# A soft mixture of experts inside an eight-core kernel: four groups of logits kept in SBUF, maximum chain and first expert moved, fewer dummy products

### What is the reference?

```python
x = _layernorm(x, norm_g, norm_b)
se = _layernorm(slot_embeds, slot_g, slot_b) * scale
logits = jnp.einsum('bnd,esd->bnes', x, se)
dispatch = jax.nn.softmax(logits, axis=1)                 # over the tokens
combine = jax.nn.softmax(logits.reshape(B, N, -1), -1)    # over the 1024 slots
slots = jnp.einsum('bnd,bnes->besd', x, dispatch)
gate = jax.nn.gelu(jnp.einsum('besd,edf->besf', slots, Wg) + bg, approximate=False)
up = jnp.einsum('besd,edf->besf', slots, Wu) + bu
eout = jnp.einsum('besf,efo->beso', gate * up, Wd) + bd
return jnp.einsum('bns,bso->bno', combine, eout.reshape(B, -1, D))
```

### What was edited?

1. Logits of groups 0 to 3 are copied from their banks into `CTT` (SBUF) by VectorE instead of being computed again later; the running maximum takes them from there, by three additional operations in steps of groups 2 to 4. The maximum is added to them by VectorE, and all eight exponentials read SBUF. TensorE loses 4 double products of logits and the 4 small ones that added the maximum.
2. The turn of `MXS` stands one step earlier in TensorE's order, the reduction and split of it one step earlier in VectorE's, ahead of that step's other work; three copies in the split are written as maxima of a value with itself; the turn back and its copy stand one step earlier relative to the pipeline's old numbering too.
3. Groups are taken in the order 4, 5, 6, 7, 0, 1, 2, 3, two per step; the experts' first step (`M2E`) is step 26 instead of 29.
4. The first expert's Gelu and up products go to banks 2 and 3 (used until then for turning and slots) and wait for those alone; the later ones alternate between (0, 1) and (4, 5).
5. Dummy products ahead of the transposes: 4 instead of 9 before `m2`, 5 instead of 9 before `m3`.

```diff
@@ -90,7 +90,7 @@
     up_ps=4 * E1, dn_ps=4 * E1, t=E1, acc=E1 - 1, y_ps=1, done=1)
 per("m2", xpt=1, lt_ps=8, ex=8, rz=8, ed=8, pd_ps=8, pd=8, sl_ps=8, sl=8,
     gu_ps=2 * E2, gelu=2 * E2, ht=2 * E2, high=8 + 2 * E2, low=8 + 2 * E2, dn_ps=E2, eo=E2, es_ps=8, es=8,
-    mx=8, turn_ps=2, less=7, nmt=2, l_ps=5, ctt=8, cm_ps=8, done=1)
+    mx=8, turn_ps=2, less=11, nmt=2, l_ps=1, ctt=8, cm_ps=8, done=1)
 per("m3", xx=1, xpt=3, ds_ps=1, top=7, oh_ps=1, oht=1, mk_ps=E3, xm=E3, up_ps=2 * E3,
     silu=2 * E3, sg=2 * E3, hm=2 * E3, high=2 * E3, low=2 * E3, dn_ps=2 * E3, yt=1, y_ps=1, out=1, stored=1)
 
@@ -124,9 +124,9 @@
 
 M3LAG = 3
 M1N = 11 + 4 * (E1 + 1) + 2
-M2X = 17
+M2X = 16
 M2C = M2X + 4
-M2E = M2C + 8
+M2E = M2C + 6
 M2N = M2E + 3 * (E2 + 3) + 2
 M3N = 11 + 4 * E3 + 2 * M3LAG + 1
 
@@ -291,7 +291,7 @@
         ED = [ma(4128 + 512 * i, 512, NB, N) for i in range(4)] + [AN]
         PD = [AQT, aa(4096, 512, NB, N)]
         GL = [m.rearrange("p (j n) -> p j n", j=2) for m in (ma(4128, 512), AN[:, :, :].rearrange("p b n -> p (b n)"))]
-        GU = ((4, 5), (0, 1))
+        GU = ((2, 3),) + ((0, 1), (4, 5)) * (E2 // 2)
         HT = [m.rearrange("p (j n) -> p j n", j=2) for m in (ma(6688, 512), ANT[:, :, :].rearrange("p b n -> p (b n)"))]
         HTS = [ma(4640 + 512 * i, 512).bitcast(F16).rearrange("p (j a n) -> p j a n", j=2, a=2) for i in range(2)]
         EO = [ma(5664 + 512 * i, 512, NB, 2 * SL2) for i in range(2)]
@@ -387,7 +387,7 @@
 
         LOGITS, TURNED, SLOTS = (0, 1, 4, 7), 2, (3, 6)
 
-        OVER_SLOTS = (6, 7, 4, 5, 2, 3, 0, 1)
+        OVER_SLOTS = (4, 5, 6, 7, 0, 1, 2, 3)
         KEY_BANKS = dict(a2=(5, 4, 5, 4), a3=(5, 4, 5, 4))
         block = ctx.enter_context(nc.Block())
 
@@ -764,7 +764,7 @@
                         after("gu_ps", 2 * e + j + 1)
                         if e >= 2:
                             after("ht", 2 * (e - 2) + j + 1)
-                        act.activation(GL[e % 2][:, j, :], bank(GU[e % 2][j], 0, 256), ACT.Gelu, scale=1.0 / WS,
+                        act.activation(GL[e % 2][:, j, :], bank(GU[e][j], 0, 256), ACT.Gelu, scale=1.0 / WS,
                                        bias=vec("bgu", 2 * e + j)).then_inc(sem["m2_gelu"], 1)
                     if 2 <= e <= E2 + 1 and j == 0:
                         f = e - 2
@@ -801,21 +801,20 @@
                     if j == 0 and 0 <= k < 8:
                         after("sl", k + 1)
                         act.activation(SLS[:, 2 * k:2 * k + 2, 0, :], SLT[k % 2], ACT.Copy).then_inc(sem["m2_high"], 1)
-                    if s == M2X + 3:
+                    if s == M2X + 2:
                         after("turn_ps", 2)
                         copy(NMT[0:2, 0:T], bank(5, 0, T, 2), "m2_nmt")
 
-                    if 0 <= s - M2C < 8:
-                        k = OVER_SLOTS[s - M2C]
-                        if s == M2C:
+                    i, j = divmod(s - M2C, 2)
+                    if j == 0 and 0 <= i < 3:
+                        if i == 0:
                             after("l_ps")
                             after("pd_ps", 5)
                             copy(NMB[:, :, :], bank4(5), "m2_nmt")
-                        if k < 4:
-                            after("l_ps", s - M2C - 2)
-                        else:
-                            after("less", 3 + s - M2C + 1)
-                        act.activation(CTT[:, k, :, :], bank4(LOGITS[k % 4]) if k < 4 else CTT[:, k, :, :], ACT.Exp).then_inc(sem["m2_ctt"], 1)
+                        for n in ((0, 1), (2, 3), (4, 5, 6, 7))[i]:
+                            k = OVER_SLOTS[n]
+                            after("less", 3 + n + 1)
+                            act.activation(CTT[:, k, :, :], CTT[:, k, :, :], ACT.Exp).then_inc(sem["m2_ctt"], 1)
 
             def m3():
                 v = turn("m3")
@@ -1234,9 +1233,11 @@
                     e, j = divmod(s - M2E, 3)
                     if 0 <= e < E2 and j < 2:
                         after("gelu", 2 * e + j + 1)
+                        if e == 1:
+                            after("low", 8)
                         if e >= 2:
                             after("low", 8 + 2 * (e - 2) + j + 1)
-                        dve.scalar_tensor_tensor(HT[e % 2][:, j, :], bank(GU[e % 2][j], 256, 512), BUS[:, 2 * e + j:2 * e + j + 1],
+                        dve.scalar_tensor_tensor(HT[e % 2][:, j, :], bank(GU[e][j], 256, 512), BUS[:, 2 * e + j:2 * e + j + 1],
                                                  GL[e % 2][:, j, :], ALU.add, ALU.mult).then_inc(sem["m2_ht"], 1)
 
                     k, j = divmod(s - 1, 2)
@@ -1245,9 +1246,19 @@
                         if k:
                             after("mx", k)
                         dve.tensor_reduce(NM2[:, k, :], bank4(LOGITS[k % 4]), AX.X, ALU.max, negate=True)
-                        last = dve.tensor_copy(MXS[:, :, :], bank4(0)) if k == 0 else \
+                        if 2 <= k < 5:
+                            step(dve.tensor_tensor(MXS[:, :, :], CTT[:, k - 1, :, :], CTT[:, 0, :, :] if k == 2 else MXS[:, :, :], ALU.max))
+                        last = dve.tensor_copy(CTT[:, k, :, :], bank4(LOGITS[k])) if k < 4 else \
                             dve.tensor_tensor(MXS[:, :, :], bank4(LOGITS[k % 4]), MXS[:, :, :], ALU.max)
                         last.then_inc(sem["m2_mx"], 1)
+                    if s == M2X:
+                        after("turn_ps", 1)
+                        dve.tensor_reduce(MX4, bank4(5), AX.X, ALU.max, negate=True).then_inc(sem["m2_less"], 1)
+                        after("less", 1)
+                        dve.tensor_tensor(MXH, MX4, MX4, ALU.max).then_inc(sem["m2_less"], 1)
+                        after("less", 2)
+                        dve.tensor_tensor(HLF[:, :, 0], MXH, MXH, ALU.max)
+                        dve.tensor_tensor(HLF[:, :, 1], MX4, MXH, ALU.subtract).then_inc(sem["m2_less"], 1)
                     k, j = divmod(s - 3, 2)
                     if j == 0 and 0 <= k < 8:
                         after("ex", k + 1)
@@ -1262,20 +1273,13 @@
                                           bank4(SLOTS[k % 2]).rearrange("p b (a s) -> p b a s", a=2), vec("norm_g"), vec("norm_b"),
                                           ALU.mult, ALU.add).then_inc(sem["m2_sl"], 1)
 
-                    if s == M2X + 1:
-                        after("turn_ps", 1)
-                        dve.tensor_reduce(MX4, bank4(5), AX.X, ALU.max, negate=True).then_inc(sem["m2_less"], 1)
-                        after("less", 1)
-                        dve.tensor_copy(MXH, MX4).then_inc(sem["m2_less"], 1)
-                        after("less", 2)
-                        dve.tensor_copy(HLF[:, :, 0], MXH)
-                        dve.tensor_tensor(HLF[:, :, 1], MX4, MXH, ALU.subtract).then_inc(sem["m2_less"], 1)
-
                     if 0 <= s - M2C < 4:
-                        if s == M2C:
-                            after("nmt", 2)
-                        k = OVER_SLOTS[s - M2C]
-                        dve.tensor_tensor(CTT[:, k, :, :], bank4(LOGITS[k % 4]), NMB[:, :, :], ALU.add).then_inc(sem["m2_less"], 1)
+                        after("nmt", 2)
+                        after("ex", 8)
+                        for n in (2 * (s - M2C), 2 * (s - M2C) + 1):
+                            k = OVER_SLOTS[n]
+                            pair = (bank4(LOGITS[k % 4]), NMB[:, :, :]) if k >= 4 else (bank4(5), CTT[:, k, :, :])
+                            dve.tensor_tensor(CTT[:, k, :, :], *pair, ALU.add).then_inc(sem["m2_less"], 1)
 
                 after("cm_ps", 8)
                 for h in range(2):
@@ -1767,7 +1771,7 @@
                     pe.wait_ge(sem["m2_" + name], v("m2_" + name, k))
                 for s in range(M2N):
                     if s == 0:
-                        warm(5, 9)
+                        warm(5, 4)
                         turned(0, MH, "mn_xh", v("mn_xh", 1)).then_inc(sem["mn_xh_ps"], 1)
                         pe.wait_ge(*ready("set", 2))
                         after("xpt")
@@ -1809,14 +1813,18 @@
                         pe.wait_ge(*ready("wl", PIECES))
                     if 0 <= e < E2 and j < 2:
                         if e == 0 and j == 0:
-                            after("low", 8)
-                            after("ctt", 5)
+                            after("pd", 8)
+                            after("sl", 7)
+                        if e % 2 == 0 and j == 0:
+                            after("low", e // 2 + 1)
                         if e == 1:
-                            after("ctt", 8)
+                            after("less", 5)
+                        if e == 2:
+                            after("less", 11)
                         if e >= 2:
                             after("ht", 2 * (e - 2) + j + 1)
                         for i, w in enumerate((WGS, WUS)):
```

(19 more changed lines are left out.)

### What does the profiler show before the change?

The page is one execution under the profiler, slowest core; times in us unless marked ns, Lnnn a source line. Parts: engine busy times, 40 slices in busy tenths (PEclk is TensorE's granted clock), DMA queues, the critical chain, the costliest instruction groups (busy, mean ns, idle before and its releaser), DMA issues.

```text
span 362.6 us, 5654 instructions; the slowest of 8 cores (355.0 to 362.6 us)
## 1 busy us (share of the span) xinstructions
PE 301.8 (83%) x2100; PEld 180.5 (50%) x2102; DVE 212.9 (59%) x491; ACT 197.5 (54%) x417; POOL 127.2 (35%) x133
## 2 busy tenths in 40 slices
PE   2886697679799997989887886999977598899993
PEld 2553264534234343446644644789854486434441
DVE  2699844446477676654548862333334665459982
ACT  2220325536598880366519976778833695226552
POOL 3425454260000001056224943444512292306562
PEclk9996699899899998999579998999998755689998
DMA  8992000060345630000000000000000000000000
GB/s 153 319 319 113 0 0 3 0 232 0 118 127 220 231 116 2 0 3 2 3 0 0 2 1 2 0 2 0 3 3 0 2 2 2 0 2 0 0 4 29
DMA packets 3363, 18.24 MB, mean 50 GB/s; under 512 B 639, under 2 KB 895, under 8 KB 1799
## 3 DMA queue, kind: packets, MB, share of 16 engines
q1 hardware_dynamic: 3191, 17.63, 15.2%
q10 hardware_dynamic: 144, 0.25, 0.2%
HBM read 17.61 MB, written 0.26 MB: 49 GB/s over the span
## 4 chain that ended last, share of the span: by engine, by line
PE 53%; DVE 19%; ACT 14%; issue 6%; POOL 4%; DMA 2%; POOLq 0%; SPq 0%; ACTq 0%; DVEq 0%
PE PS L1745 6%; PE PS L1369 5%; PE PS L1373 5%; PE PS L1375 5%; PE PS L1374 5%; ACT MA L790 3%; DMA ROW<-in_rows 2%; DVE MA L1102 2%; PE PS L1737 2%; POOL MA L468 2%; PE PS L1739 2%; PE PS L1738 2%; PE PS L1857 2%; PE PS L1602 1%; PE PS L1636 1%
## 5 line engine op out<-in xcount | busy, mean ns | idle before, releaser
L402 POOL TENSOR_TENSOR ARS<-AVE,EXPO 128x4 f32<-128x4 f32 x8 | 8.1, 1016 | 83.2 <-DVE AVE L883 83.2
L498 POOL TENSOR_TENSOR MA<-MA 120x1024 f16<-120x1024 f32 x12 | 25.4, 2127 | 28.4 <-ACT MA L694 28.3
L1745 PE MATMUL PS<-MA,W 128*128 128x512 f32 x64 | 33.1, 607 | 0.0
L1369 PE MATMUL PS<-SELX 128*128 128x512 f16 x86 | 28.0, 472 | 1.3 <-ACT SET L644 1.3
L717 ACT ACTIVATE MA<-PS,B1P 128x512 f32<-128x512 f32 x32 | 21.9, 686 | 12.4 <-PE PS L1745 8.0
L546 POOL TENSOR_TENSOR MA<-MA 128x512 f16<-128x512 f32 x16 | 18.5, 1158 | 24.6 <-ACT MA L846 24.6
L1102 DVE TENSOR_REDUCE MA<-PS 128x4 f32<-128x480 f32 x32 | 19.5, 652 | 11.0 <-PE PS L1602 10.9
L557 ACT ACTIVATE ANT<-PS 128x256 f32<-128x256 f32 (+2 forms) x15 | 6.4, 426 | 33.1 <-PE PS L1559 15.1
L557 ACT ACTIVATE MA<-PS 128x512 f32<-128x512 f32 (+3 forms) x37 | 16.2, 456 | 13.8 <-PE PS L1585 7.4
L688 ACT ACTIVATE MA<-PS 120x1024 f32<-120x1024 f32 x16 | 16.4, 1025 | 6.3 <-PE PS L1636 6.0
L1239 DVE SCALAR_TENSOR_TENSOR MA<-PS,BUS,MA 128x256 f32<-128x256 f32 x16 | 7.7, 484 | 19.4 <-ACT MA L767 19.4
(11 more groups left out here) (382 smaller groups left out, 905.8 us busy)
## 6 DMA issues: line engine op xcount, KB each, us to landing
AA<-in_split SPq DMA_DIRECT2D x9, 1024.0 KB, 4.9
W<-in_w SPq DMA_DIRECT2D x2, 2048.0 KB, 19.7
MA<-in_mid SPq DMA_DIRECT2D x1, 1216.0 KB, 13.0
SELX<-in_select SPq DMA_DIRECT2D x1, 512.0 KB, 16.9
ROW<-in_rows SPq DMA_DIRECT2D x1, 449.0 KB, 8.5
EAR<-in_early SPq DMA_DIRECT2D x1, 384.0 KB, 5.7
X<-in_x SPq DMA_DIRECT2D x1, 256.0 KB, 3.6
LAT<-in_late SPq DMA_DIRECT2D x1, 256.0 KB, 16.7
```

The lines of the kernel that those rows point to most:

```text
L498: pool.tensor_tensor(ETL[u % 3][0:S2], ET[u % 2][0:S2], ETH[u % 3][0:S2], ALU.subtract).then_inc(sem["at_etl"], 1)
L1369: mm(bank(k), SELX[:, SEL_QH, 0, :], SELX[:, SEL_QH, :, :], start=True, stop=True)
L1745: mm(bank((4, 0)[(e - 1) % 2]), W2[:, e - 1, c, :], HID[:, c, :], start=(c == 0), stop=(c == 3)).then_inc(sem["m1_dn_ps"], 1)
```

### What were the times without the change?

| | before |
|---|---|
| time, median of 3 | 365.14 us |
| profiled execution, its own time | 364.45 us |
| span of its slowest core | 362.6 us (cores 355.0 to 362.6) |
| PE / DVE / ACT / POOL busy | 83% / 59% / 54% / 35% |
| chain that ended last, by engine | PE 53%, DVE 19%, ACT 14%, issue 6%, POOL 4% |

### What happened to the run time?

Change in run time: +0.94%.

The changed kernel takes 368.3 us against 365.0 us (medians of 20 runs each); the ratio is 1.0094, 95% interval 1.0068 to 1.012. It is slower by about 3.4 us. Ratios compare fast executions alone (in some executions of either kernel the cores of a die show a lower granted clock and the time is some per cent longer), each with runs of the kernel before made beside it, so they are not exactly the quotients of the medians. The profiled execution took 368.55 us, with a span of 366.8 us on the slowest core (cores 361.7 to 366.8).

What follows compares the result with a forecast made beforehand. Where the change acts, ScalarE and the chain for the maximum were taken to bound the kernel, not TensorE. The sum was 365.14 - 1.2 + 0.2, about 364.1 us, range 362.2 to 366.2.

Steps and rivals of the forecast that it cites:

- the shortened heads: Ahead of m2 and m3: 0.2 to 0.3 and 0.4 us to gain, a later clock rise costing about as much; counted 0.
- strongest way to the other side: Clock at half after shortened heads and before the experts, 1 to 2 us in each place, VectorE additions in full: 366.8 us.
- The VectorE maxima: Groups 2 to 4 of m2: three added operations of about 0.65 us, some 1.2 us of them reaching ScalarE.
- The maximum chain: In m2: loses a queue place and slow casts, turned-back maximum some 2.5 us earlier, filling ScalarE's 2.01 us of idling.
- The sum for the second mixture: In m2, queues laid out by hand: first Gelu 1.0 to 1.4 us earlier, a shift that reaches the end.
- the recomputed logits on TensorE: In m2: about 5.5 us removed, mostly hidden behind ScalarE's exponentials, so worth little in itself.
- The clock before the experts: TensorE idles longer before the first down product, where it already fell to half clock: up to 0.5 us lost.

### Why was the prediction wrong?

**The main cause.** The kernel became slower by 0.94% (3.4 us) because the dummy products ahead of the two feed-forward parts were cut from 9 to 4 and 5. The dummies kept TensorE at work while the layernorm ran, and with 9 of them its granted clock rose from 1.2 to 2.4 GHz about at the transposes (0.50 until 186 us, 0.90 from 186 to 188, 1.00 after). With 4 and 5 it stayed at 0.50 until about 193.6 us in the second mixture and until about 326.7 us in the last part. Cutting the dummies in the kernel before, with nothing else changed, gave a ratio of 1.0131 (1.0086 to 1.0176); putting all 9 back in the changed kernel gave 1.0006 (0.997 to 1.0042).

**Where it showed.** From the normalized input of the last part (VectorE's output of the layernorm) to VectorE's first product in its experts (`SG`) the time went from 13.30 to 16.65 us. ScalarE's copy of the transposed input came 0.4 us earlier, as forecast, but the 16 distance products at half clock cost 1.55 us more. The six dummies and the transposes behind them cost only 0.2 us more, since there the kernel before was at half clock too (granted clock 0.53 from 316 to 318 us). The two small bf16 products, the five dummies and the first products with weights behind those cost 2.0 us more. In the second mixture the first exponential came 0.9 us later. With the 9 dummies back before the last part alone, its 3.35 us were won back.

**The step that failed.** The prediction counted the shortened heads as 0. It had the mechanism: the dummies ran at half clock, the clock rose right at the transposes, and with a gap "it may rise later". But it priced that with the first logits only, as "about as much" as the 0.2 to 0.4 us won. Net of what the shorter heads gained, the price was 3.35 us in the last part and 0.9 us in the second mixture. Behind the transposes of the last part stand small dependent products, further dummies and the first products with weights, all on the chain, and the prediction had none of them in its sum. Its strongest way to the other side, 366.8 us, had this mechanism at 1 to 2 us in each of two places; it was given too small a chance, and still lay 1.5 us under the measured time.

**The VectorE maxima.** A second term was mis-sized. The change gives VectorE three additional maxima over the logits kept in SBUF. The prediction put them at 0.65 us each and 1.2 us of them on ScalarE. Where GpSimd was at work beside them they took 1.04 us (the first of the three 0.72 to 1.15 us, the other two 1.04 us on every core), 2.8 to 3.2 us together, and the stretch of the dispatch exponentials grew from 15.0 to 17.5 us. With 9 dummies and without the three operations (a kernel that leaves part of the maximum out) it was 15.0 us again. That term was 2.5 us, not 1.2: longer operations, and less slack around them than assumed.

**The maximum chain.** Forecast was that the turned-back maximum reaches ScalarE some 2.5 us earlier. Between the last dispatch exponential and the first combine exponential the changed kernel needs 4.5 us instead of 7.8, so the chain itself gained 3.3 us. But it starts behind the exponentials that the maxima delay: counted from the transposed copy, the turned-back maximum came after 22.2 us with 9 dummies and 23.2 us before, 1.0 us earlier, and after 19.9 us with the three maxima left out. Two copies of the split were rewritten as maxima (the third operation of the split was no copy). The first gained nothing (0.80 us as a cast, 0.83 us as a maximum with bf16 output), the second fell from 1.16 to 0.16 us. From the first combine exponential to the first Gelu 0.55 us more are needed; one more copy and one more conversion now stand among the exponentials.

**The sum for the second mixture** with 9 dummies is 35.20 us against 35.45 before, a gain of 0.25 us where 1.2 us was forecast: 3.3 us gained by the chain, 2.5 us given back by the maxima, 0.55 us by ScalarE's queue behind it. That the recomputed logits on TensorE were worth little in themselves fits this sum, but no run took them away alone.

**The clock before the experts.** Forecast up to 0.5 us lost to the longer idle time of TensorE before the first down product. From the first Gelu to the last expert's copy the changed kernel needs 44.10 us against 43.40, but kernels with the same program in that stretch, and other dummies or maxima ahead of it, gave 43.45 to 44.05. That this idle time costs something was not tested alone and stays open.

The Trainium skill, TensorE: Matmul & The Clock Gate, section What's actually happening, says that "the default state is throttled, and activity releases the throttle". The traces agree as to direction: in the second mixture the granted clock was 1.00 at 188 us with 9 dummies, and 0.50 until after 192 us with 4.

### What carries over to other kernels?

Dummy products that end where the real work begins are not slack of the queue: before cutting them, read the granted clock behind them and price every TensorE instruction on the chain up to the place where it would rise again, not only the first. Change their number alone, apart from other edits; here one line in each head hid a stage that had come out even. And price an operation added to an engine in a stretch where that engine leads at its duration beside what the neighbouring engines do at that moment: of 2.8 to 3.2 us added to VectorE here, 2.5 us reached the exponentials.

### What did the runs show of the hardware?

VectorE's maximum of two f32 operands in SBUF, 128 x 512, took 1.04 us where GpSimd ran its own 1.04 us operation over it, against 0.69 us for the same shape in the first mixture, where GpSimd ran a single operation of 1.02 us between 100 and 145 us. The first of the three varied with the overlap from core to core: 0.72 us with 0.18 us of overlap, 0.78 with 0.23, 1.04 with 0.49, 1.15 with 0.60 (cores 3, 0, 6 and 2). What was left of such an operation when GpSimd's ended was 0.55 us every time, in all 120 of them in the five profiles that have these operations (0.545 to 0.551): the rows fit a VectorE operation that advances only once GpSimd's is over. The reduction from PSUM at 199.12 us kept its 0.69 us under a GpSimd operation that began at 199.18. Line L1250 (the second and third of the maxima) and L1217 (first mixture) in the changed kernel, with durations in ns (minimum, median and maximum):

```profile
L1250 DVE TENSOR_TENSOR MA<-AA,MA x2: 1039/1040/1040, 197.3 to 199.7; 128x512 f32<-128x512 f32 x2
```

```profile
L1217 DVE TENSOR_TENSOR MA<-MA,AA x7: 691/692/693, 104.9 to 139.7; 128x512 f32<-128x512 f32 x7
```

The Trainium skill, Advanced Engine Details and Errata, section GPSIMD Details, says that GpSimd shares a read and a write interface with VectorE and conflicts with its instructions that have two SBUF inputs; the rows agree, with 0.35 us as the size for these operations. No run moved the GpSimd operation away, so the cause is read from the overlap and not shown by an experiment.

The clock level after a head differed from core to core in one execution of one program. With 7 dummies two cores of eight were late at the second mixture and three at the last part; with 4 and 5 dummies held back until just before the transposes, three cores had the last part at 13.0 to 13.3 us and five at 16.7 to 16.9 us. With 9 dummies no core was late for the first products of either part (24 of 24 and 32 of 32), but in the last part the clock fell again on most cores before the first products with weights: with 9 dummies in both heads of the changed kernel the stretch took 11.4 us on the one core where it did not fall, 13.2 to 13.4 us on six, and 14.7 us on the slowest core, where it rose again latest.
